# A two-layer graph network on one core: reordered opening, split first stacks, and a closing step with folded gate halvings and a halved store

**Trace summary.** The page is one execution under the profiler, slowest core; times in us unless marked ns, Lnnn a source line. Parts: engine busy times, 40 slices in busy tenths (PEclk is TensorE's granted clock), DMA queues, the critical chain, the costliest instruction groups (busy, mean ns, idle before and its releaser), DMA issues.

```text
span 610.3 us, 14954 instructions
## 1 busy us (share of the span) xinstructions
PE 567.8 (93%) x4922; PEld 509.6 (84%) x4922; DVE 432.5 (71%) x988; ACT 470.7 (77%) x1531; POOL 453.7 (74%) x323
## 2 busy tenths in 40 slices
PE   3556899999999999999999999999999999999994
PEld 2445798989899898989898998989898998989792
DVE  3696558778685858778686858687786858585524
ACT  2475596969797897969697888969697978969421
POOL 5895387978879797979788797979788797962230
PEclk9867699999999999999999999999999999999998
DMA  4992191826446281917355372918264453700000
GB/s 125 266 248 40 57 204 36 205 65 178 93 137 121 104 172 34 220 56 184 74 164 103 124 143 68 208 34 205 63 177 89 140 102 109 153 19 19 1 20 17
DMA packets 53484, 69.85 MB, mean 114 GB/s; under 512 B 4697, under 2 KB 41200, under 8 KB 49488
## 3 DMA queue, kind: packets, MB, share of 16 engines
q1 hardware_dynamic: 53456, 69.50, 46.7%
HBM read 48.32 MB, written 20.97 MB: 114 GB/s over the span
## 4 chain that ended last, share of the span: by engine, by line
PE 88%; DVE 4%; POOL 3%; ACT 2%; issue 2%; DMA 0%; SPq 0%; DVEq 0%; ACTq 0%; POOLq 0%
PE ps L1088 18%; PE ps_t L1135 10%; PE ps_s L1147 6%; PE ps L1098 5%; PE ps_s L1046 4%; PE ps_s L1300 3%; PE ps L1101 3%; PE ps L1202 2%; PE ps_s L1011 2%; PE ps L1221 2%; PE ps L1243 2%; PE ps_s L1267 2%; PE ps_t L1059 2%; PE ps_s L1155 2%; PE ps_s L1156 2%; PE ps_s L1157 2%
## 5 line engine op out<-in xcount | busy, mean ns | idle before, releaser
L553 ACT ACTIVATE prob<-prob,minus_max 128x128 f32<-128x128 f32 x512 | 198.1, 393 | 53.6 <-DVE minus_max L803 53.6
L426 POOL TENSOR_TENSOR prob<-prob,neg 128x1024 f32<-128x1024 f32 x64 | 152.0, 2374 | 5.0
L422 POOL TENSOR_TENSOR prob<-adj_t,we 128x1024 f32<-128x1024 f32 x64 | 121.5, 1898 | 23.0 <-PE ps_t L1135 16.7
L553 ACT ACTIVATION_READ_ACCUMULATOR prob<-prob,minus_max 128x1 f32 x512 | 98.5, 192 | 0.0
L803 DVE TENSOR_REDUCE minus_max<-prob 128x8 f32<-128x1024 f32 x64 | 77.9, 1218 | 1.7
L1135 PE MATMUL ps_t<-ident,prob 128*128 128x128 f32 x512 | 71.1, 284 | 0.0
L565 ACT ACTIVATE probT<-ps_t 128x512 f32<-128x512 f32 x128 | 68.7, 591 | 2.4 <-PE ps_t L1135 2.0
L1135 PEld LDWEIGHTS ps_t<-ident,prob 128*128 128x128 f32 x512 | 58.1, 145 | 5.6 <-issue 3.8
L758 DVE TENSOR_TENSOR prob<-ps_s,prob 128x1024 f32<-128x1024 f32 x48 | 57.6, 1199 | 0.0
L483 POOL TENSOR_TENSOR rstd<-ve,minus_half 128x4 f32<-128x4 f32 x16 | 16.3, 1018 | 49.1 <-DVE ve L925 49.1
L1088 PE MATMUL ps<-pair_hi,w_hi 128*128 128x256 f32 x144 | 45.2, 314 | 0.7 <-DVE late L784 0.7
(11 more groups left out here) (190 smaller groups left out, 1685.9 us busy)
## 6 DMA issues: line engine op xcount, KB each, us to landing
Q<-qk_dram SPq DMA_DIRECT2D x60, 256.0 KB, 4.6
qk_dram<-q_split SPq DMA_DIRECT2D x16, 512.0 KB, 2.8
qk_dram<-k_split SPq DMA_DIRECT2D x16, 512.0 KB, 3.5
K<-qk_dram SPq DMA_DIRECT2D x64, 128.0 KB, 7.7
K<-qk_dram SPq DMA_DIRECT2D x30, 256.0 KB, 7.5
xt<-in_x_dram SPq DMA_DIRECT2D x16, 256.0 KB, 4.8
adj_t<-in_adj_dram SPq DMA_DIRECT2D x16, 256.0 KB, 2.8
xr<-in_x_dram SPq DMA_DIRECT2D x16, 256.0 KB, 2.8
```

The lines of the kernel that those rows point to most:

```text
L422: gp.tensor_tensor(prob[:, b], adj_t[:, parity, b].unsqueeze(1).broadcast_to([P, H, P]), we[:, :].unsqueeze(2).broadcast_to([P, H, P]), AL ...
L426: gp.tensor_tensor(prob[:, b], prob[:, b], neg[:, b].unsqueeze(1).broadcast_to([P, H, P]), ALU.add).then_inc(edge_made, 1)
L553: last = nc.scalar.activation(prob[:, b, h], prob[:, b, h], ACT.Exp, bias=minus_max[:, b, h:h + 1], accum_out=sums[:, b, h:h + 1])
```

**Timings so far.**

| | us |
|---|---|
| median of 3 runs | 610.37 (606.84 to 610.49) |
| the profiled execution, its own time | 612.07 |
| its span in the trace | 610.3 |
| PE busy | 567.8 (93%) |
| ACT busy | 470.7 (77%) |
| POOL busy | 453.7 (74%) |
| DVE busy | 432.5 (71%) |

**Task.**

```python
# G graph batch of 64 graphs, 128 nodes, 128 features; adj is both edge weight and mask
def gnn0(h, edge, adj_mask, W_q, W_k, W_v, W_e, W_o):       # 8 heads of 16
    q, k, v = (heads(h @ W.T) for W in (W_q, W_k, W_v))
    scores = einsum('bhid,bhjd->bhij', q, k) / sqrt(16) + einsum('bij,h->bhij', edge, W_e[:, 0])
    attn = softmax(where(adj_mask[:, None], scores, -inf), axis=-1)
    return merge(einsum('bhij,bhjd->bhid', attn, v)) @ W_o.T

def gnn1(x, mask, ...):
    xc = transpose(x, (0, 2, 1))
    h = relu(bn1(conv1d(xc, conv1_w, 0)))                   # 1 tap
    h = bn2(conv1d(h, conv2_w, 8))                          # 17 taps
    x_conv = transpose(relu(h + xc), (0, 2, 1))
    s = x @ w_se.T + b_se
    A = exp(-squared_distance(s, s)) * mask
    x_nmp = einsum('bnm,bmd->bnd', A, relu(x @ w_msg.T + b_msg))
    gi = concatenate([x_conv, x_nmp], -1) @ w_ih.T + b_ih
    gh = x @ w_hh.T + b_hh
    r = sigmoid(gi_r + gh_r); z = sigmoid(gi_z + gh_z)
    n = tanh(gi_n + r * gh_n)
    return (1 - z) * n + z * x

h = maximum(layernorm(x), 0); x = x + gnn0(h, adj, adj, W_q, W_k, W_v, W_e, W_o)
h = maximum(layernorm(x), 0); x = x + gnn1(h, adj, ...)
```

**Patch.** In the opening, DVE adds the edge terms and takes the row maxima of graphs 1 to 3 of group 0 one after another, with `parameters()`, the setups and the statistics of group 2 behind them; the mask of group 0 is built earlier in step -1, and GpSimd waits for `xn1_made` of group 1 before the second graph's edge term. The tap blocks from `FIRST_TAPS` on are cast by DVE alone. Group 1's stacks come in two halves of two graphs, as group 0's do, and the loads of `xr` and `xt[:, 0]` move from step -1 to step 0. In the closing step the bias copy `ghn`, `n_lo` and the product with `W_HZ` come earlier. The sigmoids' halvings (`0.5 * tanh + 0.5`) are folded into the operations that use them. The last group's output is added and stored in two halves.

```diff
--- before.py
+++ after.py
@@ -233,6 +233,7 @@
                  "xn1_made", "xn2_made", "stats1", "moments1", "stats2", "moments2"))
         qk_lo_made = [sem(f"{n}_lo_made") for n in ("q", "k")]
         msg_added = sem("msg_added")
+        half_made = sem("half_made")
         odd_added, odd_taken = sem("odd_added"), sem("odd_taken")
 
         (edge_scaled, edge_made, res_made, h1_lo_made, var1_made, rstd1_made, var2_made, rstd2_made,
@@ -367,7 +368,7 @@
                                 sp.dma_start(stack[row:row + size, 1 - q, :, graphs, :].rearrange("p a b n -> p a (b n)")
                                              .bitcast(F32), src[at:at + size, :, columns]).then_inc(landed_, 16)
 
-                if starting:
+                if starting or opening:
                     stacks(slice(0, 2 * P), slice(0, 2), qk_first)
                     stacks(slice(2 * P, 4 * P), slice(2, 4), qk_stacked)
                 elif has(t + 1):
@@ -375,16 +376,23 @@
                 if starting:
                     sp.dma_start(adj_t[:, 1], adj_g[1]).then_inc(adj_in[1], 16)
                     sp.dma_start(c2_n, conv2_w).then_inc(ld_c2, 16)
+                if opening:
                     sp.dma_start(xr[:, :, :], x_g[0]).then_inc(xr_in, 16)
                     groups(sp, xn1_made, 0)
                     sp.dma_start(xt[:, 0], x_g[2]).then_inc(x_in[0], 16)
                 if has(t - 2):
-                    groups(sp, out_made, t - 2)
-                    sp.dma_start(out_g[t - 2], out_t[:, q]).then_inc(out_st[q], 16)
+                    if after_closing(t):
+                        sp.wait_ge(half_made, 1)
+                        sp.dma_start(out_g[t - 2][:, 0:2], out_t[:, q, 0:2]).then_inc(out_st[q], 16)
+                        groups(sp, out_made, t - 2)
+                        sp.dma_start(out_g[t - 2][:, 2:G], out_t[:, q, 2:G]).then_inc(out_st[q], 16)
+                    else:
+                        groups(sp, out_made, t - 2)
+                        sp.dma_start(out_g[t - 2], out_t[:, q]).then_inc(out_st[q], 16)
 
             run(sp, step)
             for q in range(2):
-                sp.wait_ge(out_st[q], 16 * (NG // 2))
+                sp.wait_ge(out_st[q], 16 * (NG // 2 + q))
 
 
         @block.gpsimd
@@ -465,6 +473,8 @@
                     groups(gp, mask_made, t + 1)
                     for b in range(G):
                         count(gp, probT_full, t * (2 * G) + (2 * b + 2) if has(t) else 0)
+                        if b == 1 and isinstance(t, int) and t == -1:
+                            groups(gp, xn1_made, 1)
                         edge(t + 1, b, 1 - q)
                         if b == 2 and isinstance(t, int) and t == -1:
 
@@ -630,6 +640,11 @@
                     nc.scalar.activation(msg[:, :, :], msg[:, :, :], ACT.Relu).then_inc(msg_made, 1)
                 copy_probT(0)
                 exp(t, 2)
+                if closing(t):
+                    groups(act, ghn_full, l)
+                    groups(act, rg_made, l - 1)
+                    nc.scalar.activation(ghn[:, :], ps_ghn, ACT.Identity,
+                                         bias=vec[:, V_HH + 2:V_HH + 3]).then_inc(ghn_made, 1)
                 if has(l):
                     groups(act, dist_full, l)
                     groups(act, AT_made, l - 1)
@@ -652,13 +667,11 @@
                     groups(act, nmp_full, l)
                     groups(act, gin_full, l - 1)
                     nc.scalar.activation(n_hi[:, :], ps_nmp, ACT.Copy).then_inc(n_hi_made, 1)
-                if has(l):
+                if has(l) and not closing(t):
                     groups(act, ghn_full, l)
                     groups(act, rg_made, l - 1)
                     nc.scalar.activation(ghn[:, :], ps_ghn, ACT.Identity,
                                          bias=vec[:, V_HH + 2:V_HH + 3]).then_inc(ghn_made, 1)
-                if opening:
-                    setup(FIRST_TAPS + 4, SU)
                 exp(p, 0, range(0, H // 2))
                 if has(l):
                     groups(act, y_made, l)
@@ -691,7 +704,7 @@
                     bl = batches[n - 4]
                     hi, lo = (w[:, bl[0]:bl[-1] + 1, :].rearrange("p a b -> p (a b)") for w in (w_hi, w_lo))
                     src = ps_setup[n % 2][:, 0:len(bl) * P]
-                    if FIRST_TAPS <= n < FIRST_TAPS + 4:
+                    if n >= FIRST_TAPS:
                         dve.wait_ge(su_full, n + 1)
                         V_.tensor_copy(hi, src).then_inc(su_hi, 1)
                     dve.wait_ge(su_hi, n + 1)
@@ -814,30 +827,33 @@
                     groups(dve, z_full, l - 1)
                     V_.scalar_tensor_tensor(h2_lo[:, :], ps_h2T, 0.0, h2_hi[:, :].bitcast(F32), ALU.max, ALU.subtract
                                             ).then_inc(h2_lo_made, 1)
-                if has(l - 1):
+                if after_closing(t):
+                    groups(dve, rg_made, l - 1)
+                    groups(dve, gin_full, l - 1)
+                    V_.scalar_tensor_tensor(cand[:, :], rg[:, :], 0.5, ps_gin, ALU.mult, ALU.add).then_inc(cand_made, 1)
+                    groups(dve, z_tanh_made, l - 1)
+                    V_.scalar_tensor_tensor(zh[:, :], rz[:, 1], 1.0, h2[:, q], ALU.add, ALU.mult).then_inc(zh_made, 1)
+                    groups(dve, nn_made, l - 1)
+                    V_.scalar_tensor_tensor(zn[:, :], rz[:, 1], 1.0, nn[:, :], ALU.subtract, ALU.mult).then_inc(zn_made, 1)
+                    groups(dve, zh_made, l - 1)
+                    groups(dve, zn_made, l - 1)
+                    groups(dve, outT_full, l - 2)
+                    V_.tensor_tensor(oT[:, :, :].rearrange("p b n -> p (b n)"), zh[:, :], zn[:, :],
+                                     ALU.subtract).then_inc(oT_made, 1)
+                elif has(l - 1):
                     groups(dve, one_z_made, l - 1)
                     V_.tensor_scalar(rz[:, 1], rz[:, 1], 0.5, 0.5, ALU.mult, ALU.add).then_inc(z_made, 1)
                     groups(dve, rg_made, l - 1)
                     groups(dve, gin_full, l - 1)
                     groups(dve, nn_made, l - 2)
                     V_.tensor_tensor(cand[:, :], ps_gin, rg[:, :], ALU.add).then_inc(cand_made, 1)
-                if after_closing(t):
-                    groups(dve, z_made, l - 1)
-                    V_.tensor_tensor(zh[:, :], h2[:, q], rz[:, 1], ALU.mult).then_inc(zh_made, 1)
-                    groups(dve, nn_made, l - 1)
-                    V_.tensor_tensor(zn[:, :], one_z[:, :], nn[:, :], ALU.mult).then_inc(zn_made, 1)
-                    groups(dve, zh_made, l - 1)
-                    groups(dve, zn_made, l - 1)
-                    groups(dve, outT_full, l - 2)
-                    V_.tensor_tensor(oT[:, :, :].rearrange("p b n -> p (b n)"), zh[:, :], zn[:, :],
-                                     ALU.add).then_inc(oT_made, 1)
                 if starting:
+                    mask(0, 0)
                     moments_1(1, 1)
                     hidden_lo(0)
                     low_qk(0, 0)
                     low_qk(1, 0)
                     normalise_1(1, 1)
-                    mask(0, 0)
                     setup(2, 3)
                     hidden_lo(1)
                     setup(3, 5)
@@ -847,19 +863,17 @@
                 elif not opening:
                     hidden_lo(p)
                 if opening:
-                    add_edge(t, 1)
-                    row_max(t, 1)
-                    parameters()
+                    for b in range(1, G):
+                        add_edge(t, b)
+                        row_max(t, b)
                     groups(dve, edge_made, t, G)
                     mask(p, 1 - q)
-                    add_edge(t, 2)
-                    row_max(t, 2)
+                    setup(FIRST_TAPS, FIRST_TAPS + 2)
                     denominator(t, 0)
-                    add_edge(t, 3)
-                    row_max(t, 3)
-                    setup(FIRST_TAPS, FIRST_TAPS + 4)
                     denominator(t, 1)
+                    setup(FIRST_TAPS + 2, FIRST_TAPS + 4)
                     denominator(t, 2)
+                    setup(FIRST_TAPS + 4, FIRST_TAPS + 5)
                 elif not starting:
                     add_edge(t, 1)
                     if has(p):
@@ -891,22 +905,33 @@
                 if has(t - 2):
                     groups(dve, outT_full, t - 2)
                     count(dve, out_st[q], (t - 2 - q) * 8)
-                    V_.tensor_tensor(out_t[:, q].rearrange("p b n -> p (b n)"), ps_outT,
-                                     x2[:, q].rearrange("p b n -> p (b n)"), ALU.add).then_inc(out_made, 1)
+                    if after_closing(t):
+                        for half, made in ((0, half_made), (2, out_made)):
+                            V_.scalar_tensor_tensor(out_t[:, q, half:half + 2].rearrange("p b n -> p (b n)"),
+                                                    ps_outT[:, half * P:(half + 2) * P], 0.5,
```

(56 more changed lines are left out.)

**Outcome.** Faster: a run takes 1.3% less time than it did.

The kernel with the change takes 602.01 us (median of 6 runs, 599.13 to 603.64); the kernel before took 609.58 us (median of 6 runs, 606.84 to 612.08; three of them are the runs of the table before). The ratio is 0.9868, with a 95% interval of 0.9836 to 0.9901: about 8 us, or 1.3%, faster. The profiled execution took 603.61 us; its span is 601.6 us against 610.3 before, so the two traces differ by 8.7 us.

The account below looks back on a forecast made before the run. PE is busy without a gap through the middle, so only the two ends count: 610.4 - 3.4 (opening) - 3.6 (closing) = 603.4 us, in a range of 599.0 to 607.0.

Parts of the forecast that it names:

- the opening: Start of the kernel: whatever is saved there shifts every later step; first full step about 3.4 us earlier.
- the closing: Chain that ends the kernel: about 3.3 us from earlier work and folded operations, plus 0.3 us from storing in halves.
- DVE's stall in the parameters: Between maxima of graphs 1 and 2: tiny operations seem to wait for POOL; graph 3's maximum about 7 us sooner without them.
- The attention product `aT`: Before step 1: put at 52 to 53 us instead of 55.56.
- The earlier mask: Opening: with the maxima in one run, it should end graph 3's maximum near 35 us instead of 42.4; no separate size.
- the giving back: Just ahead of aT: parameters stand beside POOL's edge terms of group 1 and may again cost up to 6 us.
- the gates: Last step: W_HZ matmuls leave PE's last run and n_lo no longer holds PE; about 2.1 us together.
- the folded halvings: Last step, before the candidate: the halving at 600.78 and the two behind it vanish, by itself 1.2 us.
- the halved store: End of the kernel: storing the output in halves may give 0.3 us more.
- The way to a slower kernel: Group 1's doubled stack DMAs: xr landing near 65 us would start x2 5 to 6 us later, for 612 us.

Follow-up runs that it names:

- a kernel with the old closing at the same clock: The kernel before with only the edge additions and maxima of graphs 1 to 3 in one run; 604.67 us, ratio 0.9923.

**Why the prediction was right.**

**The outcome.** The forecast was 603.4 us, between 599.0 and 607.0, by a sum of 3.4 us from the opening and 3.6 from the closing. Measured were 602.0 us, ratio 0.9868 (0.9836 to 0.9901). The cause is two separate gains at the two ends of the kernel, with nothing changed between: from the start of step 1 (the first step of the steady pipeline) to the first gate tanh of group 14, at the end of step 15, the two traces differ by 0.18 us in 510. The opening gave 5.58 us in the traces (step 1 begins at 58.27 us instead of 63.85), the closing 3.30. With the closing edits alone the kernel took 603.5 us (ratio 0.9924), with only the maxima of graphs 1 to 3 put in one run 604.7 (0.9923). Both ratios flatter the part: in these two traces step 1 took 2.2 to 2.4 us less, and the way from one gate tanh to the next in step 16 took 1.6 us less than with the same closing in the traces before and after, by the granted clock alone. So the parts are priced by fixed points of the traces. That the sum came within 1.4 us of the measured median is partly luck: the opening was put 2.2 us too low, the closing 0.3 too high, and the runs of the changed kernel alone spread over 4.5 us.

**Opening: DVE's stall in the parameters held the softmax.** VectorE takes the row maxima of four graphs, and ScalarE's exponentials of each graph need them. It was forecast that the six small parameter operations between the maxima of graphs 1 and 2 held the exponentials, as one of them lasted exactly as long as the GpSimd operation beside it, and that in one run the last maximum would end near 35 us instead of 42.4 and the exponentials gain about 5. Right: it ended at 35.40, and the exponentials of the last graph began at 38.56 instead of 44.00. With only the maxima put in one run, step 1 began at 60.30 us, against 63.85 and 62.43 in two traces with the old opening. And with the parameters put back between the maxima of the changed kernel, where GpSimd happened to idle, an operation of 128x2 took 0.17 us that takes 2.31 beside a GpSimd operation of 2.34. The Trainium skill states the mechanism ("SBUF — State Buffer", Who interferes with whom): VectorE and GpSimd share one pair of SBUF ports under an exclusive lock, which a `tensor_tensor` with both inputs in SBUF contends for, as a `tensor_scalar` in a two-port mode does. By that rule, the trace agrees: the 128x2 operations on SBUF alone that met a running GpSimd operation lasted until it ended, up to 2.31 us, while the product `aT`, with one input in PSUM, took its usual 0.69 us beside one, and in the trace of before a reciprocal of 128x8, with a single input, took 0.19 beside one.

**Opening: the size was too small.** The term that missed is 3.4 us for the opening; measured were 5.58, of which up to 1.4 may be clock, since with the old opening step 1 began at 63.85 in one trace and at 62.43 in another (against the latter the gain is 4.16). Two parts were mis-sized. The attention product `aT` was put at 52 to 53 us and came at 50.77 (55.56 before). And the way from `aT` to the residual sum `x2` was taken as unchanged, while it fell from 3.79 (55.56 to 59.35) to 2.99 us (50.77 to 53.76), since two weight splits, of 0.28 and 0.68 us, no longer stand in it. The earlier mask was part of the estimate without a size of its own; with the mask late again step 1 began 2.33 us later (60.60), so it gives that much of the opening. The rest, 3.25 us, falls by subtraction to the order of maxima and setups, the moved casts and the clock together; what each of these gave, no run shows.

**Opening: the giving back.** It was forecast that the parameters, moved ahead of `aT`, would cost up to 6 us there. They did cost: they took 5.1 us (45.74 to 50.85), and PE waited 5.51 us for `aT`. That the change still gains is because the stall has moved from in front of the exponentials to behind them, and because the exponentials and everything hanging on them had come earlier. There is more to be had: with the parameters put back between the maxima, into GpSimd's idle stretch, step 1 began at 56.21 us, 2.06 earlier, and the kernel took 598.0 us, ratio 0.9804 (0.9755 to 0.9853), an interval that overlaps that of the change.

**Closing.** Three items were forecast: 2.1 us for the gates, no longer held by `n_lo` and no longer behind the three `W_HZ` matmuls, 1.2 for the folded halvings, 0.3 for the halved store. Measured in the traces were 1.90, 1.14 and 0.26. With the closing edits alone, beside a kernel with the old closing at the same clock, the first two were 1.91 and 1.14. The mechanism and each size held: PE's standstill of 1.16 us behind the last tap is gone, and four DVE operations between the tanh and `cand` became one.

**The way to a slower kernel.** It was that the doubled number of stack DMAs would bring the residual input `xr` too late. It did not: `xr` was issued at 44.96 us and landed within 4.1, before `x2` at 53.76. With group 1's stacks in whole DMAs again the kernel took 600.5 us, ratio 0.987, and step 1 began within 0.25 us of the changed kernel's: as long as PE then waits for `aT`, the halves neither help nor hurt.

**What to carry to other kernels.**

In this kernel a tiny VectorE operation on SBUF operands cost what the GpSimd operation beside it still had to run, 2.31 us instead of 0.17 at most, and a chain of six paid that two or three times, as the links between slipped in where one GpSimd operation ended and the next began. Look in GpSimd's timeline for a stretch where it idles, and try the chain there, even in the middle of the critical work; then look at what else has moved beside GpSimd, as the 128x4 addition did here. At the end of a kernel read the chain link by link: operations that only rescale a result (0.42 to 0.44 us each here) fold into the ones that read it, and a producer that queues behind a later one can go ahead of it. Time the parts in the trace between fixed points, as gains of 2 us in 600 do not show safely in the whole kernel's time.

**What was not expected of the hardware.**

The same code differed by several microseconds from run to run through TensorE's clock alone: the changed kernel ran between 599.13 and 603.64 us, and with group 1's stacks in whole DMAs again, an edit that moved step 1 by 0.25 us, its span was 597.8 us instead of 601.6. PE's busy time and granted clock in two windows (window, length, busy and count, PEclk, DMA share, GB/s), for the changed kernel and then for whole stacks:

```profile
64.00:72.00 8.00, 8.00 (x47) 0.79 0.33 129
572.00:576.00 4.00, 4.00 (x16) 0.57 0.01 2
```

```profile
64.00:72.00 8.00, 8.00 (x66) 1.00 0.45 158
572.00:576.00 4.00, 4.00 (x29) 1.00 0.01 5
```

In both, the clock had fallen from 2.4 to 1.2 GHz near 50 us, where PE waited for `aT`. After the same idle of 3.8 us ahead of step 1, and under PE's unbroken work from there, it came back to 2.4 near 67 us in one and near 63 us in the other; step 1 took 37.74 us from its first transposes to those of step 2 in one (58.27 to 96.01) and 35.82 in the other (58.52 to 94.34). In step 16 it fell to 1.2 GHz from 572.5 to about 576 us, behind the short waits around the tanh, in one and not in the other, and the way from tanh to tanh took 24.49 and 22.87 us. The Trainium skill says of the cold matmuls at the start of a kernel that their number is "run-variable" for one and the same kernel ("TensorE: Matmul & The Clock Gate", Part 1); these traces show the same behind a wait: the matmuls of step 1 stayed at 1.2 GHz until near 67 us or only until near 63. Together this is 3.5 us that no edit made, against 8.7 between the traces before and after. Those two stood in like clocks (step 1 took 37.64 and 37.74 us), so little of it is in their difference, other than the up to 1.4 us ahead of step 1; it is why the closing was compared with a run at a like clock.
